# The last sum of a softplus on GpSimd instead of VectorE, its logarithm in SBUF, and a later place for three steps of VectorE

### Which function is being tuned?

```python
xc = silu(conv1d(x @ W_in.T) + b_conv)
dt = jax.nn.softplus(x_dbl[..., :RK] @ W_dt.T + b_dt)
a  = jnp.exp(dt[..., None] * A)                      # 16 states per channel
bx = dt[..., None] * Bm[:, :, None, :] * xc[..., None]
def step(h, inp):
    a_t, b_t, c_t = inp
    h = a_t * h + b_t
    return (h, jnp.einsum('bdn,bn->bd', h, c_t))
y  = (ys + xc * D_par) * silu(z)
ym = y @ W_outp.T
yn = layernorm(ym, g_norm1, b_norm1)                 # "second norm"
yn = gelu(yn @ W_fc1.T + b_fc1) @ W_fc2.T + b_fc2
ym = yn + skip_scale * xs                            # "mixing sum", then W_out, batch norm, silu
```

### Which lines change?

The last sum of the softplus, `dt_sum`, moves from VectorE to GpSimd. GpSimd doesn't read the logarithm from PSUM: ScalarE writes it to `vab` in SBUF, over e, and so waits until GpSimd has added e (`p_x1`). With that, `W2` is free after `dt_abs`, and two waits of TensorE go from `p_dts` to `p_ab`; `z_copy`, which writes `vab` too, waits for `p_dts`. The slots of twelve steps change.

```diff
-F_X1, F_X2, F_DTS = 13, 15, 17
-B_YZ, B_OUTP, B_YMC, B_YVAR, B_YRSTD, B_YN = LAG + 1, 9, 10, 11, 13, 15
-B_FC1, B_GELU, B_FC2, B_XI, B_XK = 19, 21, 23, 25, 26
-U_LOADX, U_HAT, U_MEAN, U_CEN, U_SQ, U_VAR, U_RSTD, U_XG, U_XN, U_SHIFT = 0, 3, 4, 5, 6, 7, 8, 9, 10, 11
-U_XG1, U_WOUT, U_FIN, U_RES = 26, 27, 29, 31
+F_X1, F_X2, F_DTS = 12, 15, 18
+B_YZ, B_OUTP, B_YMC, B_YVAR, B_YRSTD, B_YN = LAG + 1, 9, 10, 11, 13, 19
+B_FC1, B_GELU, B_FC2, B_XI, B_XK = 20, 22, 24, 28, 29
+U_LOADX, U_HAT, U_MEAN, U_CEN, U_SQ, U_VAR, U_RSTD, U_XG, U_XN, U_SHIFT = 0, 3, 4, 5, 6, 7, 8, 12, 14, 15
+U_XG1, U_WOUT, U_FIN, U_RES = 29, 29, 31, 1
...
+            def dt_sum(u, j, c):
+                s = 2 * u + j
+                t = slice(c * T, (c + 1) * T)
+                pool.wait_ge(p_x2, 2 * s + c + 1)
+                pool.tensor_tensor(dt[:, j, t], vab[:, t], rlu[:, t], ALU.add).then_inc(p_dts, 1)
...
-                        if j == 0:
-                            if s == U_RES and exists(u - 1):
-                                result(u - 1)
+                            if s == F_DTS + c and exists(fu):
+                                dt_sum(fu, fj, c)
+                        if j == 1 and s == U_RES and exists(u - 1):
+                            result(u - 1)
...
             def z_copy(u, j):
+                wait(act, p_dts, 2 * s)
...
-                act.activation(W2, wlog[:, :], ACT.Ln).then_inc(p_ln, 1)
+                act.wait_ge(p_x1, 2 * s + 2)
+                act.activation(vab[:, :], wlog[:, :], ACT.Ln).then_inc(p_ln, 1)
...
             def proj_z(u, j):
-                wait(pe, p_dts, 2 * s)
+                wait(pe, p_ab, s)
...
             def fc1(u, j):
-                    pe.wait_ge(p_dts, 2 * (s + 2) + 2)
+                    pe.wait_ge(p_ab, s + 3)
...
-            def dt_sum(u, j, c):
-                s = 2 * u + j
-                t = slice(c * T, (c + 1) * T)
-                dve.wait_ge(p_x2, 2 * s + c + 1)
-                dve.tensor_tensor(dt[:, j, t], PS[:, W_BANK + c, :], rlu[:, t], ALU.add).then_inc(p_dts, 1)
...
-                        for c in range(2):
-                            if s == F_DTS + c and exists(fu):
-                                dt_sum(fu, fj, c)
```

### What does the profiler show before the change?

The page is one execution under the profiler, slowest core; times in us unless marked ns, Lnnn a source line. Parts: engine busy times, 40 slices in busy tenths (PEclk is TensorE's granted clock), DMA queues, the critical chain, the costliest instruction groups (busy, mean ns, idle before and its releaser), DMA issues.

```text
span 19616.2 us, 195521 instructions
## 1 busy us (share of the span) xinstructions
PE 15286.7 (78%) x32306; PEld 5654.1 (29%) x32306; DVE 17704.0 (90%) x20130; ACT 12301.4 (63%) x16084; POOL 12803.1 (65%) x13777
## 2 busy tenths in 40 slices
PE   2777878787878787878787878787878787878787
PEld 1332222222222222222222222222222222222222
DVE  8888999999999999999999999999999999999998
ACT  0114666666666666666666666666666666666666
POOL 0004777777777777777777777777777777777776
PEclk9988888888888888888888888888888888888888
DMA  4335777777777777777777777777777777777777
GB/s 169 113 113 191 255 258 255 258 255 258 255 258 255 259 254 259 255 259 255 259 255 259 255 258 255 258 256 258 255 258 256 257 256 258 256 258 256 258 255 236
DMA packets 1353745, 4807.92 MB, mean 245 GB/s; under 512 B 157016, under 2 KB 157536, under 8 KB 1337312
## 3 DMA queue, kind: packets, MB, share of 16 engines
q1 hardware_dynamic: 1256416, 4572.24, 69.5%
q10 hardware_dynamic: 79872, 168.09, 2.8%
q0 software_dynamic: 17408, 67.11, 0.9%
HBM read 4571.69 MB, written 167.77 MB: 242 GB/s over the span
## 4 chain that ended last, share of the span: by engine, by line
PE 28%; DVE 26%; ACT 22%; issue 20%; DVEq 1%; ACTq 1%; DMA 0%; SPq 0%; POOL 0%; POOLq 0%
PE PS L820 14%; DVE arena L1090 13%; ACT arena L610 5%; DVE PS L1081 4%; PE PS L817 4%; DVE arena L1013 4%; PE PS L791 3%; PE PS L800 2%; PE PS L808 2%; ACT L580 2%; ACT wlog L550 1%; ACT arena L580 1%; ACT vab L536 1%; ACT vab L541 1%; ACT wlog L546 1%
## 5 line engine op out<-in xcount | busy, mean ns | idle before, releaser
L383 POOL TENSOR_TENSOR arena<-arena 128x512 f32<-128x512 f32 x8192 | 10603.4, 1296 | 2997.2 <-DVE arena L1090 2793.1
L1090 DVE TENSOR_TENSOR_SCAN arena<-arena,init,PS 128x512 f32<-128x512 f32 x8192 | 10410.4, 1271 | 0.0
L820 PE MATMUL PS<-arena,ident 128*128 128x512 f32 x16384 | 8490.5, 652 | 668.6 <-POOL arena L383 651.2
L610 ACT ACTIVATE arena<-dt,aneg 128x512 f32<-128x512 f32 x8192 | 5645.1, 715 | 3156.8 <-DVE arena L1090 3046.4
L1081 DVE TENSOR_TENSOR PS<-arena,PS 128x512 f32<-128x512 f32 x8192 | 5552.7, 678 | 115.8 <-DVE PS L1057 106.8
L820 PEld LDWEIGHTS PS<-arena,ident 128*128 128x128 f32 x16384 | 3246.8, 207 | 5816.5 <-issue 3432.7
L791 PE MATMUL PS<-yn,wfc 64*128 64x512 f32 x2048 | 1494.8, 1116 | 1611.7 <-DVE dt L1051 1301.5
L377 POOL TENSOR_TENSOR init<-arena,keepc 128x2 f32<-128x2 f32 x4096 | 789.2, 193 | 1822.5 <-DVE arena L1090 1821.6
L817 PE MATMUL PS<-xc,dgd 128*128 128x512 f32 x1024 | 941.8, 1018 | 1051.8 <-DVE yz L1098 1051.8
L748 PE MATMUL PS<-xn,wconv 128*128 128x512 f32 x2048 | 994.0, 607 | 276.0 <-ACT vab L520 276.0
L707 PE MATMUL PS<-arena,dgw 128*128 128x512 f32 x2048 | 940.5, 620 | 313.9 <-DVE dgw L999 169.7
(11 more groups left out here) (152 smaller groups left out, 13726.7 us busy)
## 6 DMA issues: line engine op xcount, KB each, us to landing
arena<-bc_scratch SPq DMA_DIRECT2D x8192, 512.0 KB, 4.8
xn<-xn ACTq DMA_DIRECT2D x512, 128.5 KB, 2.4
arena<-in_x SPq DMA_DIRECT2D x64, 1024.0 KB, 4.8
x_scratch<-arena POOLq DMA_DIRECT2D x64, 1024.0 KB, 4.6
xl<-x_scratch ACTq DMA_DIRECT2D x128, 512.0 KB, 6.3
arena<-x_scratch SPq DMA_DIRECT2D x128, 512.0 KB, 5.2
out_y<-fin SPq DMA_DIRECT2D x128, 512.0 KB, 5.6
arena<-in_x SPq DMA_DIRECT2D x48, 1152.0 KB, 5.0
```

The source lines that it names most:

```text
L383: pool.tensor_tensor(prod[:, r, :], hst[:, r, :], crep[:, q % RING, :], ALU.mult).then_inc(q_prod, 1)
L610: act.activation(decay[:, q % DEEP, :], dt[:, j, c * T:(c + 1) * T], ACT.Exp, scale=aneg[:, n:n + 1]).then_inc(q_exp, 1)
L820: pe.matmul(PS[:, Y_BANK, :], ident[:, :], prod[:, q % DEEP, :], start=False, stop=(n == NS - 1), skip_group_check=True).then_inc(q_sum, 1)
L1090: dve.tensor_tensor_scan(hst[:, q % DEEP, :], decay[:, q % DEEP, :], PS[:, drive_bank(q), :], init[:, q:q + 1], ALU.mult, ALU.add).then_in ...
```

### How long did it take before?

| | before |
|---|---|
| time, median of 3 | 19618.22 us |
| time of the profiled execution | 19617.87 us |
| its span | 19616.2 us |
| VectorE busy | 17704.0 us (90%) |
| TensorE busy | 15286.7 us (78%) |
| GpSimd busy | 12803.1 us (65%) |
| ScalarE busy | 12301.4 us (63%) |
| stretch 10000 to 10558 us: VectorE, TensorE, GpSimd, ScalarE busy | 507.92, 445.73, 397.08, 378.70 us |
| the same stretch: granted TensorE clock, DMA share | 0.85, 0.76 |

### What was expected?

VectorE was taken to bound the scan part. At best 13.8 us a unit gained, less 1.8 us of stalls, gives 12.0 us, times 128 units 1536 us: forecast 18080 us, range 17850 to 18500.

### Did it help?

New time over old: 0.922, so faster.

| | before | after |
|---|---|---|
| time, median | 19617.83 us | 18086.98 us (18081.22 to 18094.32, 4 runs) |
| ratio to before | | 0.922, 95% interval 0.9204 to 0.9236 |
| span of the profiled execution | 19616.2 us | 18079.6 us |
| VectorE busy | 17704.0 us (90%) | 17290.4 us (96%) |
| GpSimd busy | 12803.1 us (65%) | 13384.5 us (74%) |

The kernel is 1531 us faster. Over 128 units that is 12.0 us a unit.

The account below looks back on a forecast made before the run.

Parts of the forecast that it names:

- That VectorE sets the pace: In the scan part VectorE was taken as the pacing engine: its scans never wait, and a unit takes 139.6 us.
- The four sums, 2.4 us a unit: Softplus sums leaving VectorE: each occupies it for 0.59 us, so 2.4 us a unit was to go.
- The end of the norm's and the scale's waits: VectorE's second norm and group-norm scale: waits of at most 4.5 and 1.5 us should end, at about 1.8 us a slot.
- The mixing sum "just fits": VectorE's mixing sum, three slots later, its network about one: some 3.5 us of room against waits of at most 3.0 us.
- the reciprocal root and later decays: ScalarE steps behind the logarithm, which waits for GpSimd's sum of e: some 2 us later in one of the two halves.
- The new stalls, 1.8 us a unit: Allowance for new or remaining stalls from GpSimd's added sums, ScalarE's delay and a busy TensorE: 1.8 us a unit.
- 13.8 us at best: Most a unit could gain on VectorE, from the four sums and the three waits; times 128 units 1770 us.
- the way to a slower kernel that the prediction gave: GpSimd's lag, through the C rows, starves VectorE of B rows over 7 us each half: about 19700 us; chance slower 0.03.
- The output matmul and its SiLU, two slots later: These steps were to push the next projection on a TensorE already 80% busy; no separate size given.

### Why the prediction came out as it did

**The main cause** of the 1531 us is that three steps of VectorE (the second norm, the mixing sum and the scale of the group norm), which works its list in order, no longer meet their input too early. With only the slots moved, and the sum left on VectorE, the kernel took 18313.88 us: 1304 us of the gain. VectorE's waits for other engines in these steps fell from 11.4 us to 2.8 us in a unit of 139.6 us, 8.6 us, and its own work fell from 128.2 to 125.0 us. These are all of the 11.8 us by which a unit of the window became shorter. How much of it the later norm, the later scale or the later mixing sum is worth by itself is not measured, but the last is needed: with everything as in the kernel after and only the mixing sum back at slot 25, the kernel took 19438.19 us, one run.

**That VectorE sets the pace: right.** In all eight kernels measured, the time of a unit less VectorE's waits is 128 us with the four sums on it and 124.7 to 125.4 us without them. So TensorE, GpSimd and the DMA queues, all busier in the window than before, took nothing from it that shows except by those waits.

**The four sums, 2.4 us a unit: right in kind, a little small.** VectorE's own work fell by 3.2 us in the window. The product of dt and x became shorter as well, from 898 ns to 795 ns, four times a unit, which is another 0.4 us; where the last 0.4 us came from is not shown. But this gain is to be had only where VectorE has time in hand: with the sum moved and every other step left at its slot, the kernel became 433 us slower (20050.17 us). The logarithm then waits 2.6 us for GpSimd, and the second norm behind it waits 5.3 us instead of 2.6 us in each half. On top of the new slots the same move, with one step of the softplus a slot earlier and the sum a slot later, is worth 227 us (18313.88 to 18086.98).

**The end of the norm's and the scale's waits, by moving the steps four and three slots later: right.** Both are 0.0 in the profile after.

**The mixing sum "just fits": this step failed.** The prediction set two slots of room, 3.5 us, against a longest wait of 3.0 us and concluded that the wait would end. It ended in one half, with the 0.5 us to spare that its sum gives:

```profile
10118.16 1.94 PE L809 MATMUL PS<-arena,wfc 128*64 128x512 f32 x8
10120.63 0.67 DVE L1070 TENSOR_TENSOR xi<-PS,xk 128x512 f32<-128x512 f32 x1
```

The last matmuls of the network end at 10120.10 us, and the mixing sum starts at 10120.63 us. In the other half it stayed, 24.8 us in the window or 2.8 us a unit. The prediction let the network follow its slot numbers, but in the middle of it is the GELU on ScalarE, which is late in the half with the group norm: its table load starts 5.2 and 8.1 us after the norm there, at 10045.42 and 10174.57 us, against 3.2 us in the other half. There were two reasons for that. One was named in the prediction, ScalarE's wait for GpSimd at the logarithm, but its price was charged to "the reciprocal root and later decays" and not to the GELU; with the logarithm written into `dt` instead, where it need not wait, the kernel took 17875.52 us, 211 us less. The other was overlooked: the diff also moves the norm output of ScalarE from slot 10 to slot 14, nearer to the GELU at slot 22 and in just that stretch. With only this moved to slot 24, behind the GELU, the kernel took 17864.34 us, 223 us less, and with both 17735.23 us, the mixing sum waiting 0.1 us a unit.

**The new stalls, 1.8 us a unit: the sum was right, its parts were not.** The prediction took 1.8 us of stalls from 13.8 us at best, and 12.0 us were measured over the whole run. In the window it is 13.8 less 11.8, 2.0 us: 2.8 us left at the mixing sum, less 0.8 us by which VectorE's own work shrank beyond the forecast. The two misses go against each other, so that the forecast of 18080 us was only 7 us off is in part luck. The queue of B and C rows was no part of it: VectorE has no wait on a DMA in the window, so the way to a slower kernel that the prediction gave, GpSimd's lag starving VectorE of B rows, didn't set in. The output matmul and its SiLU, two slots later, hold TensorE's next projection for 3.7 us in the window, and no wait of VectorE comes of it in the list.

**That the waits are added up needs care, and here it came out well by the make of the change.** In the run with only the mixing sum back at slot 25 the norm waits for nothing, and all but 180 us of the gain is gone, as the mixing sum waits 13.5 us a unit, against 4.8 us before. The end of the norm's wait, 5.2 us a unit, paid because the mixing sum moved too. It is no law that one such wait takes the other's place: with the sum moved and all other steps at their old slots, the norm's wait grew by 2.7 us a half and the mixing sum's did not shrink (2.9 us a half, 2.4 us before).

The Trainium skill has a rule for the engine of such a sum: by "GPSIMD Engine Reference", section 4.1, elementwise work belongs on VectorE, since GpSimd needs about twice as long with two inputs. The trace agrees on the price, 1267 ns on GpSimd against 666 ns on VectorE, a factor of 1.9. It bears the advice out only in part: with VectorE setting the pace the slower engine is worth 227 us here, and with the old slots it costs 433 us.

### What carries over to other kernels?

A step that meets its input too early can be moved later in the list of its engine, and that can be worth more than taking work off the engine. But where two such waits stand on the two ends of one chain through other engines, moving only the first can bring the time back at the second. Count what each engine inside the chain has ahead of its own step, in the half where it has the most, and whether it used to catch up while the first engine waited; a step that is moved later on one engine can come in front of another chain. An operation moved off the engine that sets the pace saves its time only if nothing that the engine meets soon is behind the new dependence.

### What did the runs show of the hardware?

TensorE's granted clock rose, from 0.86 to 0.90 in the window, while its busy time there rose as well, from 906.81 to 950.43 us. The level changes from one group of matmuls to the next. The first six matmuls of the network, of the same shape each time, in the kernel after:

```profile
10041.01 3.77 PE L800 MATMUL PS<-yn,wfc 64*128 64x512 f32 x6 [3.60 <-DVE yn L1064]
...
10167.31 1.98 PE L800 MATMUL PS<-yn,wfc 64*128 64x512 f32 x6 [0.81 <-DVE yn L1064]
```

The two times are apart by a factor of 1.9, near that of the two levels of the clock, 1.2 and 2.4 GHz. The slower group stands behind 3.60 us of idle time and the faster behind 0.81 us. The Trainium skill, "TensorE: Matmul & The Clock Gate", Part 1, has the same two rates and ties them to how busy the array has been. These two rows agree, but the idle time right before a group doesn't settle its level: in the kernel after with the norm output moved to slot 24, the same six took 3.77 us behind 2.10 us, and in the kernel with the logarithm written into `dt` 3.06 us behind 2.42 us. Why the clock of the whole window rose is not shown by any run. Nor is it shown that it bought time: in the four runs of the kernel with the sum moved and every other step at its old slot, the granted clock read 0.862 once and 0.883 three times, and the times lie within 1.1 us of each other.

Six additions in each half on GpSimd instead of four left VectorE's common operations nearly as they were: the drive took 676 ns and the scan 1270 ns in the kernel with the logarithm written into `dt` and so without its wait, and 681 and 1275 ns in the kernel after, against 678 and 1271 ns before.
